# Moved key products and a two-part output projection in the last eleven slots of a gated delta-rule block

**Profile.** How to read it: one execution, slowest core, us unless ns; L and a number is a source line. 1 busy time by engine, 2 the same in 40 slices (tenths; PEclk the granted TensorE clock), 3 DMA queues, 4 the chain that set the end, 5 groups by cost and what they waited for, 6 DMA issues and landing times. The chain is left out here.

```text
span 1265.7 us, 27541 instructions
## 1 busy us (share of the span) xinstructions
PE 1172.4 (93%) x9742; PEld 818.9 (65%) x9742; DVE 974.7 (77%) x2599; ACT 918.9 (73%) x2374; POOL 369.3 (29%) x283
## 2 busy tenths in 40 slices
PE   5857999999999999999999999999999998889998
PEld 4424666666666666667666666666666676667777
DVE  4785799867995799778985799578985798678653
ACT  4848878887788877897788887887887786634321
POOL 1003223332233332333323333322332233333300
PEclk9988999999999999999999999999999998999999
DMA  4204100321004200401013100410022102410000
GB/s 152 67 21 85 28 20 10 78 42 43 10 10 89 59 10 10 89 27 43 10 29 91 39 9 10 94 39 26 10 69 35 34 2 69 86 49 2 9 10 18
DMA packets 131112, 51.60 MB, mean 41 GB/s; under 512 B 103296, under 2 KB 123584, under 8 KB 130976
## 3 DMA queue, kind: packets, MB, share of 16 engines
q1 hardware_dynamic: 130976, 49.83, 17.1%
HBM read 35.99 MB, written 13.83 MB: 39 GB/s over the span
## 5 line engine op out<-in xcount | busy, mean ns | idle before, releaser
L967 POOL TENSOR_TENSOR rho<-msq,half 128x4 f32<-128x4 f32 x64 | 65.6, 1026 | 720.2 <-DVE msq L1198 720.2
L1099 DVE SCALAR_TENSOR_TENSOR acc<-raw,cw,acc 128x1024 f32<-128x1024 f32 x192 | 262.5, 1369 | 2.5
L542 PE MATMUL l<-hT,wp 128*128 128x512 f32 x472 | 225.9, 602 | 4.3 <-ACT acc L808 4.3
L542 PEld LDWEIGHTS l<-hT,wp 128*128 128x128 f32 x472 | 85.8, 194 | 72.0 <-issue 65.3
L693 PE MATMUL p<-wo,ogT 128*128 128x256 f32 x512 | 127.5, 392 | 0.0
L616 PE MATMUL gb_ps<-wz,hT 128*128 128x512 f32 x256 | 127.1, 619 | 0.0
L963 POOL TENSOR_TENSOR qe<-kq,qe 128x512 f32<-128x512 f32 x64 | 109.2, 1706 | 32.1 <-ACT qe L864 32.1
L956 POOL TENSOR_TENSOR xt<-xtc,cst 128x512 f32<-128x512 f32 x64 | 105.7, 1651 | 0.7 <-DMA xtc<-xt_scratch 0.2
L956 POOL TENSOR_TENSOR xm<-xc,cst 128x512 f32<-128x512 f32 x64 | 81.4, 1272 | 82.8 <-DMA xc<-x_scratch 76.1
L826 ACT ACTIVATE v<-tr,kabs 128x128 f32<-128x128 f32 x240 | 68.8, 371 | 49.5 <-PE tr L553 49.3
L1150 DVE TENSOR_TENSOR prod<-blk,xu 128x126 f32<-128x126 f32 (+35 forms) x488 | 100.3, 247 | 1.1
(11 more groups left out here) (233 smaller groups left out, 2525.7 us busy)
## 6 DMA issues: line engine op xcount, KB each, us to landing
wp<-wqkvT SPq DMA_DIRECT2D x64, 128.0 KB, 2.2
wz<-wzT SPq DMA_DIRECT2D x8, 512.0 KB, 4.6
nt_scratch<-xtu SPq DMA_DIRECT2D x8, 512.0 KB, 5.1
blk<-nt_scratch SPq DMA_DIRECT2D x8, 512.0 KB, 3.5
wo<-woutT SPq DMA_DIRECT2D x8, 512.0 KB, 3.6
x_scratch<-xu SPq DMA_DIRECT2D x8, 384.0 KB, 4.9
xt_scratch<-xtu SPq DMA_DIRECT2D x8, 384.0 KB, 5.3
xc<-x_scratch SPq DMA_DIRECT2D x8, 384.0 KB, 4.8
```

What stands on the lines that cost most here:

```text
L542: m = pe.matmul(proj_bank(a, hf)[:, :], wp[:, kt, t, :], hT[:, kt, hf * 512:hf * 512 + 512], start=(kt == 0), stop=(kt == KT - 1))
L1099: dve.scalar_tensor_tensor(out=acc[:, a % 2, :], in0=raw[:, a % 2, k:k + S], scalar=cw[:, col, k:k + 1], in1=acc[:, a % 2, :], op0=ALU.mul ...
```

**Old kernel.**

| what | value |
|---|---|
| time, median of three runs | 1265.91 us |
| the profiled execution's own time | 1267.49 us |
| its span | 1265.7 us |
| mean granted TensorE clock | 0.987 |
| TensorE (PE) busy | 1172.4 us, 93% |
| VectorE (DVE) busy | 974.7 us, 77% |
| ScalarE (ACT) busy | 918.9 us, 73% |
| GpSimd (POOL) busy | 369.3 us, 29% |

**Computes.**

```python
M = jnp.where(slow, jnp.einsum('bhnik,bhnjk->bhnij', k_beta, k) * decay, 0.0)
Ainv = jax.scipy.linalg.solve_triangular(eye + M, jnp.broadcast_to(eye, M.shape), lower=True)
v_t = Ainv @ v_beta
k_cum = Ainv @ (k_beta * jnp.exp(g)[..., None])
...
def step(state, x):
    q_i, k_i, v_i, kc_i, g_i, dec_i = x
    attn = jnp.where(low, jnp.einsum('bhik,bhjk->bhij', q_i, k_i) * dec_i, 0.0)
    v_new = v_i - kc_i @ state
    out_i = q_i * jnp.exp(g_i)[..., None] @ state + attn @ v_new
    ...
    state = state * jnp.exp(g_last)[..., None, None] + jnp.einsum('bhck,bhcv->bhkv', k_dec, v_new)
    return (state, out_i)
...
out = _rmsnorm_gated(core, z, norm_weight)
return out.reshape(B, S, value_dim) @ W_out.T
...
x = x + ga * _L0_attn_ref(h, ...)
h = _layernorm(x, axis=-1) * (1 + cb) + sb
x = x + gb * _L0_ffn_ref(h, L0_ffn_w1, L0_ffn_w2, L0_ffn_w3)
```

**Modification.** From slot 53 on all engines walk a second list, END_SLOT. It lacks the two projection steps. In it J.kq stands in front of A.t0 and C.y instead of behind F.ha. A new step C.yp stands behind J.y5: C.yo multiplies the first two of the four heads, C.yp the other two into the same sum, and VectorE adds the result to yacc at C.yp. The rest of the order is kept.

```diff
+END_SLOT = ["J.expand", "C.ks", "J.gate", "F.a", "A.dk", "C.og", "F.x", "J.kq", "A.t0", "C.y", "A.dexp", "J.mask", "F.ha", "C.ot", "C.o",
+            "F.b", "J.nt", "A.v0", "A.t1", "C.su", "F.hb", "A.tr0", "J.y4", "A.ntd", "A.dm", "J.z", "F.c", "A.va", "J.x4", "A.xt", "A.ln", "A.ab",
+            "F.q", "C.yo", "A.vb", "J.y5", "C.yp", "F.d", "A.tr1", "A.t2", "A.qn", "J.x5", "A.silu", "A.dg", "A.vc", "C.rho", "C.fw"]
...
-    for step in SLOT:
+    for step in SLOT if s < SLOTS - FILL else END_SLOT:
         kind, name = step.split(".")
         if kind == "C":
-            x = s - 1 if name in ("og", "ot", "yo", "fw") else s
+            x = s - 1 if name in ("og", "ot", "yo", "yp", "fw") else s
...
-                    for h in range(VG):
+                    for h in range(VG if u < END - FILL - 1 else VG // 2):
                         m = pe.matmul(p1[:, 0:D], ogT[:, h, :], wo[:, h, :], start=(h == 0), stop=(h == VG - 1))
+                    if u < END - FILL - 1:
+                        m.then_inc(yo_mm, 1)
+                elif name == "yp":
+                    for h in range(VG // 2, VG):
+                        m = pe.matmul(p1[:, 0:D], ogT[:, h, :], wo[:, h, :], start=False, stop=(h == VG - 1))
                     m.then_inc(yo_mm, 1)
...
-                elif name == "yo":
+                elif name == ("yo" if u < END - FILL - 1 else "yp"):
                     dve.wait_ge(yo_mm, u + 1)
                     dve.wait_ge(s_pro["zero"], 3)
                     dve.tensor_tensor(yacc[:, c, :], p1[:, 0:D], yacc[:, c, :], ALU.add).then_inc(yo_taken, 1)
```

More of the change, by code:

```diff
@@ L703, in _ @@
                         diagonal_gates(i[0])
-                    elif name in ("gate", "mask", "kq", "z", "y4", "x4", "y5", "x5", "ks", "y", "o", "su", "ot", "yo"):
+                    elif name in ("gate", "mask", "kq", "z", "y4", "x4", "y5", "x5", "ks", "y", "o", "su", "ot", "yo", "yp"):
                         chunk_step(name, i)
@@ L1349, in _ @@
                         products(i)
-                    elif name in ("y4", "y5", "z", "ks", "y", "su", "rho", "og", "yo", "fw"):
+                    elif name in ("y4", "y5", "z", "ks", "y", "su", "rho", "og", "yo", "yp", "fw"):
                         chunk_step(name, i)
```

**After the run.** The kernel needs nearly the same time, 0.27% less.

The changed kernel takes 1262.97 us (median of 18 runs, 1258.60 to 1265.04) against 1265.44 us for the kernel before, measured beside it (median of 18 runs). The ratio is 0.9973 with a 95% interval of 0.9961 to 0.9985: 3.4 us less, between 1.9 and 4.9 us by the interval.

The account below looks back on a forecast made before the run. TensorE was taken as the fullest engine in the last slots, with 15.3 us of waits in reach. About 4 us from key products plus 2 us from the split, less 1.5 us, gave 1265.9 - 4.5 = 1261.4 us, range 1256.5 to 1267.0 us.

Parts of the forecast that it names:

- faster by over 0.3%: Outcome class for the whole kernel's time, given a chance of 0.54; within 0.3% had 0.34, slower by over 0.3% 0.12.
- Key products: Last slots: kq's four matmuls, 1.03 us, fill TensorE's wait for r, nearly all of 9.1 us; about 4 us left.
- give some of it back in front of the output o: Copy of y no longer covered by kq: new wait of 0.2 to 0.4 us before o, about 3 us in all.
- a first wait that is short anyway: Slots with feed-forward work: the first wait was taken to be short anyway; no separate size given.
- Split projection: Last slots: half the output projection, 1.0 us, goes behind y5 into the wait for w; 2 of 6.2 us won.
- new wait for ScalarE's x4 copies: Before y5: the remaining half projection covers the copies alone, so about 0.2 us wait per slot without feed-forward work.
- VectorE keeps some of it: Last slots: where VectorE's queue is late, an earlier TensorE only waits elsewhere; 1.5 us taken off the 6 us.

Follow-up runs that it names:

- first trace before: Profile of the kernel before, nothing changed: 201.51 us from slot 52's value product to the closing slot's first transpose.
- second trace before: The kernel before, nothing changed, traced once more: 203.05 us from slot 52's value product to the closing slot's first transpose.

**Why the prediction was right in the whole and wrong in one half.**

**The main cause.** The change saves 3.4 us (0.27%) because the key products, moved ahead of the value product, fill TensorE's wait for VectorE's r in slots 53 to 58 (slot 56, the first of a group, has no such wait). Moved alone they made the kernel 0.28% faster (interval 0.04 to 0.53%), as much as the whole change, and in its trace the last slots became 3.63 us shorter, of 4.32 us with the whole change, both against the first trace before. That wait fell from 9.1 to 2.9 us with this part alone and to 5.2 us with the whole change.

**The sum.** The forecast was 4.5 us net, 1261.4 us; measured were 3.4 us and 1262.97 us. In the traces the last slots are 4.32 us shorter than in the first trace before, 5.86 us than in the second. The forecast gave faster by over 0.3% the best chance; 0.27% lies just under it. That the sum came so near is in part luck: the 2 us put on the split projection did not come from it, and VectorE's earlier start on w and a steadier clock in slots 53 and 54, which were not in the sum, stand in their place.

**Key products: about 4 us of the forecast, right in mechanism.** They were to take most of the wait for r and to give some of it back in front of the output o, 0.2 to 0.4 us a slot, because they no longer cover the copy of y. That is what happened. In slot 57 the wait for r fell from 1.09 to 0.23 us, while the output's start behind the transposes went from 0.44 to 0.73 us, a loss of 0.3 us. Slots 57 and 58 became 0.5 us shorter each with this part alone. In slots 59 to 62, with feed-forward work, nothing is won, as forecast: 76.90 us before and 76.84 us with the key products moved. The reason given, a first wait that is short anyway, doesn't hold in slot 59: there the wait shrank from 1.16 to 0.30 us, but VectorE made w 13.44 us behind the value product after 13.53 us. Of the 3.63 us that the last slots lost with this part alone, 1.58 us lie in slots 55 to 58, at full clock, and 1.98 us in slots 53 and 54, where the falls of the clock in the trace before have a share.

**Split projection: 2 us of the forecast, the step that failed.** The forecast counted the wait for VectorE's w, in front of the last merge product x5, as time that matmuls could fill. With the projection split alone the wait did fall, from 6.2 to 1.7 us, but the kernel took 0.9997 of the time before (interval 0.9977 to 1.0017). From slot 55 to 59 the wait was not TensorE's to fill: w is made when VectorE comes to it, in slot 57 behind its rounding of feed-forward weights, and there x5 starts 11.18 us after the slot's value product with the split and 11.19 us with only VectorE's add of the projection moved behind w (11.52 us before). What the change does win there is VectorE's own: this add, 0.42 us, no longer stands ahead of w. Moved alone, with TensorE's program unchanged, it took 0.68 us off slots 55 to 58 in the trace, exactly what the split took off there; the kernel's time shows neither (0.9995 of the time before, interval 0.9971 to 1.0019, with the add alone). With key products and add moved and the projection whole, the kernel took 0.9968 of the time before (0.9949 to 0.9987), no worse than the full change. The new wait for ScalarE's x4 copies was forecast at 0.2 us in each slot without feed-forward work; with the split alone it came as 0.26 us in slots 53 and 54, not at all in slots 55 to 58, and as 0.57 us in slots 59 and 61, which have such work. Beside the moved key products the split costs 0.38 us in slot 54, and 0.18 us in the slots with feed-forward work (76.67 us with the whole change, 76.49 us without the split), half of it in slot 60 and half in slot 62; the cause of the latter stays open.

**VectorE keeps some of it: right in direction, too small for the split.** The forecast took 1.5 us off the sum because VectorE was busy 18.18 of 20 us in one stretch, instead of asking which single wait a late VectorE ends. The Trainium skill's page "Perfetto Trace Analysis", section "Optimization Strategy", says that the most-contended engine can change over time within a kernel. The trace agrees: over the span of the kernel before TensorE led with 93% busy to 77%, but from 1140 to 1160 us VectorE was busy 18.18 us and TensorE 17.79 us.

**Not in the forecast: the clock in slots 53 and 54.** TensorE stood up to 2.0 us for r there in the trace before and 2.5 us in a second trace, and in both the granted clock then fell below full speed over some of the matmuls that followed (0.60 in the lowest window of 3 us). Of four traces with the key products moved, one shows a fall in these slots; of four without, all do. Slots 53 and 54 took 33.9 to 35.7 us without and 31.7 to 32.1 us with them moved. With the key products moved in these two slots alone the trace is 2.1 us shorter, but the time only 0.06% (interval from 0.23% faster to 0.11% slower), and the mean clock over the runs is 0.9891 against 0.9888. With them moved in all the last slots it is 0.9891 against 0.9886, and at equal mean clock these runs are about 2.7 us shorter than those of the kernel before beside them, give or take 1.3 us (an estimate: one slope of time over clock, about 1 us for 0.001, through all 35 runs). So most of that gain is not a higher mean clock; how much of the measured 3.4 us is stays open.

**What to carry to other kernels.**

Before a wait is counted as room for filler, look at the engine that ends it: if that engine is late with other work (w behind the work on feed-forward weights), filler shortens the listed wait and moves nothing, and the order on that engine is what to change. If it only started when this engine handed it something (r behind the product of keys and state), independent work put into the wait pays, less what the same work covered in its old place. Judge a change of a few us in a stretch by starts of the same instructions in the traces, and test each half alone.

**What the runs showed of the hardware.**

In slots 53 and 54 TensorE's granted clock fell behind single waits of 1.9 to 2.7 us, in one trace to 0.50 over a whole window, the lower level of 1.2 of 2.4 GHz. Not each such wait was followed by a fall: with VectorE's add moved alone it stayed at 1.00 behind a wait of 2.03 us in slot 53, and in the second trace before behind one of 1.89 us for w. With the add alone a later wait of 2.71 us for r ended at 1066.53 us; the windows of that trace (PE, PEld, DVE, ACT, POOL; clock, DMA):

```profile
1062.00:1065.00 3.00, 1.82 (x13) 1.18 (x12) 3.00 (x13) 1.86 (x3) 0.00 (x0) 1.00 0.19 27
1065.00:1068.00 3.00, 1.47 (x10) 1.42 (x11) 2.51 (x11) 1.76 (x3) 2.59 (x3) 0.94 0.84 296
1068.00:1071.00 3.00, 3.00 (x12) 2.54 (x12) 2.35 (x3) 1.76 (x6) 2.56 (x2) 0.50 0.47 158
```

Slot 54 took 16.17 us behind it instead of the 14.51 us of the first trace before, 1.7 us more. But a fall need not cost anything: with the key products alone the clock was at 0.55 from 1068 to 1071 us, and slots 53 and 54 took 32.04 us, the same as with the key products moved in these two slots only, where the clock stayed at 1.00 and TensorE waited 1.62 us for r at that place instead. The Trainium skill's page "TensorE: Matmul & The Clock Gate", section "What's actually happening", says that a gate gives the array half or full rate by how busy it has been recently; these rows agree, with 0.50 over a whole window as the lowest value.
